# Moving the second user of a shared PSUM bank earlier in TensorE's slot, with longer loops on three other engines

## The diff under test

TensorE's slot gets a new order. Of the two `transpose_probabilities` the second moves behind the first user of `ps_x`; `transpose_out` moves behind `transpose_leaves`; the second `project` moves to the end of the slot (in slot n = 2 it stays ahead, and `transpose_x` follows it at once, ahead of `project_out`). So in slots 0 and 1 the last `values` is followed by a `project` before the next slot begins. VectorE and ScalarE get the orders that answer to it. Their loops and that of GpSimd turn over 14 rows in place of 2, so that they turn twice in place of 14 times; TensorE's stays at one row. No instruction's operands are changed.

```diff
-    FIRST, FIRST_ROW = -1, 2
+    FIRST, FIRST_ROW, ROWS = -1, 2, 14
...
 # TensorE, slot
                 if is_quad(q - V_LAG):
                     attend(q - V_LAG, 1, turn)
-                if n == 0 and is_row(b - 2):
-                    transpose_out(b - 2, turn)
                 if is_quad(q + 1):
                     project(2 * q + 2, turn)
                 if is_quad(q - T_LAG):
                     transpose_probabilities(2 * (q - T_LAG), turn)
-                    transpose_probabilities(2 * (q - T_LAG) + 1, turn)
+                if n == 0 and is_row(b - 1):
+                    transpose_leaves(b - 1, turn)
+                if n == 0 and is_row(b - 2):
+                    transpose_out(b - 2, turn)
                 if q == 0:
                     make_lw()
                     values(0, 0, None)
-                if n == 0 and is_row(b - 1):
-                    transpose_leaves(b - 1, turn)
                 if n == 1 and is_row(b):
                     gate_logits(b, turn)
                 if n == 2 and is_row(b):
                     values(b, 3, turn)
                 if n == 3 and 0 < b + 1 < BATCH:
                     values(b + 1, 0, turn)
-                if is_quad(q + 1):
+                if is_quad(q - T_LAG):
+                    transpose_probabilities(2 * (q - T_LAG) + 1, turn)
+                if n == 2 and is_quad(q + 1):
                     project(2 * q + 3, turn)
+                if n == 2 and is_row(b + 1):
+                    transpose_x(b + 1, turn)
                 if n == 3 and is_row(b - 1):
                     leaves_out(b - 1, turn)
                 if is_quad(q - O_LAG):
...
                 if n == 1 and is_row(b):
                     values(b, 2, turn)
-                if n == 2 and is_row(b + 1):
-                    transpose_x(b + 1, turn)
+                if n != 2 and is_quad(q + 1):
+                    project(2 * q + 3, turn)
...
 # VectorE, slot
-                if n == 3 and 0 < b + 1 < BATCH:
-                    split_xt(b + 1, turn)
                 if is_quad(q):
                     mask_scores(2 * q, turn)
-                if is_quad(q - 1):
-                    invert_totals(2 * q - 1, turn)
-                if is_quad(q):
                     mask_scores(2 * q + 1, turn)
                 if is_quad(q - V_LAG):
                     split_attended(q - V_LAG, 1, turn)
+                if is_quad(q - 1):
+                    invert_totals(2 * q - 1, turn)
+                if is_quad(q - V_LAG):
+                    round_attended(q - V_LAG, turn)
+                if is_quad(q - T_LAG):
+                    keep_transposed(2 * (q - T_LAG), turn)
                 if n == 0 and is_row(b - 2):
                     finish(b - 2, turn)
-                if is_quad(q - T_LAG):
-                    keep_transposed(2 * (q - T_LAG), turn)
-                    keep_transposed(2 * (q - T_LAG) + 1, turn)
+                if n == 0 and is_row(b - 1):
+                    split_leaves(b - 1, turn)
...
+                if is_quad(q - V_LAG):
+                    split_attended(q - V_LAG, 0, turn)
...
-                if n == 0 and is_row(b - 1):
-                    split_leaves(b - 1, turn)
                 if n == 2 and is_row(b):
                     keep_values(b, 3, turn)
                 if n == 3 and 0 < b + 1 < BATCH:
                     keep_values(b + 1, 0, turn)
-                if is_quad(q - V_LAG):
-                    round_attended(q - V_LAG, turn)
-                    split_attended(q - V_LAG, 0, turn)
+                if is_quad(q - T_LAG):
+                    keep_transposed(2 * (q - T_LAG) + 1, turn)
                 if is_quad(q):
                     invert_totals(2 * q, turn)
+                if n == 2 and is_row(b + 1):
+                    split_xt(b + 1, turn)
+                if n < 2 and is_row(b):
+                    keep_values(b, n + 1, turn)
                 if n == 0 and is_row(b + 1) and is_row(b):
                     row_stats(b + 1, turn)
                 if n == 1 and is_row(b + 1):
                     normalize(b + 1, turn)
-                if n < 2 and is_row(b):
-                    keep_values(b, n + 1, turn)
...
-            run(dve, slot, 2)
+            run(dve, slot, ROWS)
 # ScalarE, slot
+                if n == 0 and is_row(b - 1):
+                    round_leaves(b - 1, turn)
                 if is_quad(q + 1):
                     keep_projected(2 * q + 2, turn)
                 if is_quad(q - T_LAG):
                     keep_transposed(2 * (q - T_LAG), turn)
-                    keep_transposed(2 * (q - T_LAG) + 1, turn)
-                if n == 0 and is_row(b - 1):
-                    round_leaves(b - 1, turn)
                 if n == 1 and is_row(b):
                     gates(b, turn)
                 if is_quad(q):
                     exponentials(2 * q + 1, 0, turn)
-                if is_quad(q + 1):
+                if is_quad(q - T_LAG):
+                    keep_transposed(2 * (q - T_LAG) + 1, turn)
+                if n == 2 and is_quad(q + 1):
+                    keep_projected(2 * q + 3, turn)
+                if n == 3 and is_row(b - 1):
+                    keep_sum(b - 1, turn)
+                if n != 2 and is_quad(q + 1):
                     keep_projected(2 * q + 3, turn)
                 if is_quad(q):
                     exponentials(2 * q + 1, 1, turn)
-                if n == 3 and is_row(b - 1):
-                    keep_sum(b - 1, turn)
...
-            run(act, slot, 2)
+            run(act, slot, ROWS)
 # GpSimd
-            run(pool, slot, 2)
+            run(pool, slot, ROWS)
```

More of the change, by code:

```diff
@@ L664, in slot @@
                     split_attended(q - V_LAG, 1, turn)
+                if is_quad(q - 1):
[4 more added lines that the diff above has]
+                    keep_transposed(2 * (q - T_LAG), turn)
                 if n == 0 and is_row(b - 2):
                     finish(b - 2, turn)
-                if is_quad(q - T_LAG):
-                    keep_transposed(2 * (q - T_LAG), turn)
-                    keep_transposed(2 * (q - T_LAG) + 1, turn)
+                if n == 0 and is_row(b - 1):
+                    split_leaves(b - 1, turn)
                 if q == 0:
                     split_weights(wv_hi[:], wv_lo[:], wv_f[:], wv_rounded, wv_split)
+                if is_quad(q - V_LAG):
+                    split_attended(q - V_LAG, 0, turn)
+                if q == 0:
                     keep_values(0, 0, None)
-                if n == 0 and is_row(b - 1):
-                    split_leaves(b - 1, turn)
                 if n == 2 and is_row(b):
@@ L687, in slot @@
                     normalize(b + 1, turn)
-                if n < 2 and is_row(b):
-                    keep_values(b, n + 1, turn)
+                if q == 0:
+                    split_out_weights()
                 if q == 1:
                     split_leaf_weights()
-                if q == 0:
-                    split_out_weights()
             V.memset(rt[:, NODES:LEAVES], 0.0)
```

## The computation

```python
x = residual                                   # (32, 256, 128) f32
xn = (x - mean) / sqrt(var + 1e-5)
# attention, heads of 64
Q, K, V = xn @ W_Q + b_Q, xn @ W_K + b_K, xn @ W_V + b_V
soft = softmax(where(causal, -inf, Q @ K.T) / 8)
attention = concat(soft @ V) @ W_O + b_O
# tree
gate = sigmoid((xn @ Wq.T) @ routers.T)        # 255 inner nodes
leaf_prob = product of g or 1 - g along each path   # 256 leaves
tree = (leaf_prob @ leaf_values) @ Wout_w.T + Wout_b
out = x + attention + tree
```

## The kernel as it stood

| | |
|---|---|
| time, median of 3 runs | 1066.04 us (1065.49 to 1067.27) |
| profiled execution, its own time | 1063.81 us |
| its span in the profile | 1062.0 us |
| TensorE (PE) busy | 987.2 us, 93% |
| ScalarE (ACT) busy | 844.0 us, 79% |
| VectorE (DVE) busy | 796.3 us, 75% |
| GpSimd (POOL) busy | 624.9 us, 59% |
| granted TensorE clock, mean | 0.998 |

### One profiled run, no edit

The page is one execution under the profiler, slowest core; times in us unless marked ns, Lnnn a source line. Parts: engine busy times, 40 slices in busy tenths (PEclk is TensorE's granted clock), DMA queues, the critical chain, the costliest instruction groups (busy, mean ns, idle before and its releaser), DMA issues.

```text
span 1062.0 us, 43539 instructions
## 1 busy us (share of the span) xinstructions
PE 987.2 (93%) x14486; PEld 893.2 (84%) x14486; DVE 796.3 (75%) x3405; ACT 844.0 (79%) x3049; POOL 624.9 (59%) x909
## 2 busy tenths in 40 slices
PE   5899999999999999999999999999999999999997
PEld 4788888888888888889889888888888888898896
DVE  4778777777777777777777777777777877777874
ACT  4878877887787787878778787887887878788883
POOL 2666556566655665655656566655556656566653
PEclk9999999999999999999999999999999999999999
DMA  4000000000000000000000000000000000000000
GB/s 129 7 8 13 11 11 5 6 10 10 11 9 7 5 10 11 11 6 10 6 11 10 11 5 6 11 10 11 5 11 5 10 11 11 6 6 9 6 7 11
DMA packets 23504, 12.46 MB, mean 12 GB/s; under 512 B 4592, under 2 KB 22768, under 8 KB 23408
## 3 DMA queue, kind: packets, MB, share of 16 engines
q1 hardware_dynamic: 23408, 11.55, 4.5%
HBM read 7.35 MB, written 4.19 MB: 11 GB/s over the span
## 4 chain that ended last, share of the span: by engine, by line
PE 57%; DVE 16%; issue 15%; ACT 10%; DVEq 1%; DMA 0%; SPq 0%; ACTq 0%
PE ps_s L346 12%; PE ps_x L396 7%; PE ps_s L333 7%; PE ps_t L287 5%; PE ps_o L396 5%; DVE v_sb L627 4%; ACT p_sb L748 4%; PE ps_w L418 4%; PE ps_t L289 3%; PE ps_t L288 3%; PE ps_x L289 3%; PE ps_x L287 3%; DVE at_hi L633 3%; PE ps_x L288 3%; ACT pt_sb L740 2%
## 5 line engine op out<-in xcount | busy, mean ns | idle before, releaser
L855 POOL TENSOR_TENSOR p_sb<-p_sb,inv 128x256 f32<-128x256 f32 (+1 forms) x512 | 413.1, 828 | 400.9 <-DVE inv L578 398.9
L748 ACT ACTIVATE p_sb<-p_sb,low 128x128 f32<-128x128 f32 (+1 forms) x1024 | 456.4, 452 | 142.5 <-DVE low L587 142.4
L587 DVE CUSTOM_DVE_ANT_0 p_sb<-ps_s,mask 128x128 f32<-128x128 f32 (+1 forms) x1024 | 303.7, 353 | 125.1 <-PE ps_s L333 112.6
L396 PE MATMUL ps_x<-pt_sb,v_sb 64*64 64x64 f32 (+2 forms) x2560 | 189.7, 273 | 46.7 <-DVE v_sb L627 26.9
L396 PEld LDWEIGHTS ps_x<-pt_sb,v_sb 64*64 64x64 f32 x2560 | 146.6, 133 | 81.4 <-issue 79.0
L748 ACT ACTIVATION_READ_ACCUMULATOR p_sb<-p_sb,low 128x1 f32 x1024 | 200.6, 196 | 0.0
L346 PE MATMUL ps_s<-ident,p_sb 128*128 128x128 f32 x1536 | 196.5, 274 | 2.4 <-DVE low L587 2.3
L333 PE MATMUL ps_s<-qk 64*64 64x192 f32 (+3 forms) x4096 | 197.0, 304 | 0.3 <-ACT qk L760 0.3
L396 PE MATMUL ps_o<-pt_sb,v_sb 64*64 64x64 f32 (+2 forms) x2560 | 192.5, 274 | 0.8 <-PE ps_o L396 0.8
L346 PEld LDWEIGHTS ps_s<-ident,p_sb 128*128 128x128 f32 x1536 | 169.7, 140 | 12.0 <-issue 5.5
L287 PE MATMUL ps_t<-xt_hi,wqk_hi 128*128 128x256 f32 x512 | 160.4, 313 | 7.0 <-ACT qk L760 7.0
(11 more groups left out here) (89 smaller groups left out, 1752.3 us busy)
## 6 DMA issues: line engine op xcount, KB each, us to landing
xin<-in_x SPq DMA_DIRECT2D x64, 64.0 KB, 2.3
out<-res SPq DMA_DIRECT2D x64, 64.0 KB, 2.1
wqt<-in_wq_t SPq DMA_DIRECT2D x2, 256.0 KB, 3.1
wkt<-in_wk_t SPq DMA_DIRECT2D x2, 256.0 KB, 4.2
wv_f<-in_wv SPq DMA_DIRECT2D x1, 512.0 KB, 6.0
bv_b<-in_bv SPq DMA_DIRECT2D x1, 512.0 KB, 7.3
wo_f<-in_wo SPq DMA_DIRECT2D x1, 512.0 KB, 3.8
lvt<-in_leaf_values_t SPq DMA_DIRECT2D x1, 128.0 KB, 2.7
```

The costliest lines, as they stand in the source:

```text
L396: last = nc.tensor.matmul(ps_at[j][h * DH:(h + 1) * DH, lo:hi], v_sb[keys, k, col:col + DH], pt_sb[(2 * q + j) % TBUF][keys, h, k * P + lo ...
L587: last = V.tensor_tensor_reduce(p_sb[p % PBUF][:, h, lo:hi], ps_s[p % 2][h][:, lo:hi], mask[:, lo:hi], 1.0, MASKED, ALU.add, ALU.min, low[ ...
L748: last = A.activation(p_sb[p % PBUF][:, h, lo:hi], p_sb[p % PBUF][:, h, lo:hi], ACT.Exp, bias=low[p % LBUF][:, h, t:t + 1], scale=-1.0, ac ...
L855: last = G.tensor_tensor(s[:, :, lo:hi], s[:, :, lo:hi], r[:, :, t:t + 1].to_broadcast([P, 2, hi - lo]), ALU.mult)
```

## Timing with the edit

The edit saved 5.4% of the run time.

The changed kernel takes 1007.5 us (median of 4 runs, 1007.37 to 1009.2) against 1065.76 us: a ratio of 0.9462, with a 95% interval from 0.9436 to 0.9487, so 58 us or 5.4% are gone.

The account below looks back on a forecast made before the run. TensorE was taken to bound the kernel, busy 987.2 of 1062.0 us. The terms gave 1066 - 43.7 - 5 + 6 = 1023 us, and 1021 us with half of the leaves' wait; range 1008 to 1046 us.

Parts of the forecast that it names:

- The hand-over of the shared bank: First `attend` in slots 0, 1 and 3: TensorE's waits for copied values (26.9 us) and split input (16.8 us) go, saving 43.7 us.
- The new tight hand-over: First user of the shared bank, now after six transposes instead of twelve: 0.05 us lost in each of 128 slots, 6 us.
- The loops' turns: Two-row loops: TensorE loses 0.3 to 0.5 us at each of the 12 turns that go, saving 5 us.
- The strongest counter-case of the prediction: First user of each slot: late `round_leaves` and masks cost TensorE 0.45 us in 128 slots, 1075 us; chance of slower 0.09.

## Afterwards

### Why the prediction was right in direction and too small in size

The main cause of the measured 58 us is the new order of the slots, not the longer loops: the new orders with the old two-row loops took 1005.8 us against 1065.1 us, as fast as the full change (1007.5 us against 1065.8 us). The order does two things. It takes TensorE's waits at the shared bank away (43.7 us before, 0.5 us after), and it lengthens VectorE's pause at a row's end, in which a loop's turn then costs 0.26 us in place of 1.66.

**The hand-over of the shared bank: right.** The prediction said that TensorE's waits for VectorE at the first `attend` of a slot, the product of probabilities and values (26.9 us for the copied values, 16.8 us for the split input) would go, since a projection or a `project_out` now lies between. After the change 0.5 us of these 43.7 us are left. They were 1.41 us for each of 31 rows, and a row without a loop turn is 31.53 - 30.17 = 1.36 us shorter.

**The new tight hand-over: right in kind, too dear.** Six transposes in place of twelve ahead of the first user were expected to cost 0.05 us a slot, 6 us. Measured were 2.4 us in all (0.8 us in 4 waits, 1.6 us in 2). The estimate of the two times was good: VectorE's copy starts 0.96 us behind the projection's first matmul in both kernels (509.38 - 508.42 and 516.42 - 515.46), and the bank comes free 0.14 us ahead of its user, where the prediction had 0.1 us. The 0.05 us a slot set against that margin had no row behind it, and in nearly all slots nothing was lost.

**The loops' turns: the step that failed.** The prediction put a turn of the two-row loops, a jump back of VectorE's, ScalarE's and GpSimd's programs, at 0.3 to 0.5 us, "TensorE runs on over most of it", and booked 5 us for the 12 turns that go. Row lengths show 33.19 us with a turn and 31.53 us without, 1.66 us a turn. With the loops lengthened to 14 rows and the old orders kept, the kernel took 1048.1 us, 17 us less; with VectorE's loop alone lengthened it took 1047.1 us, so it is VectorE's turn that costs. At such a turn in the kernel before, VectorE's masks start 1.5 us late (a pause of 2.97 us in place of 1.49), and ScalarE and GpSimd, which had 2.61 and 2.65 us of idle time, both wait for VectorE; TensorE's transposes and its users of the shared bank come last. No row of the prediction priced what TensorE loses at a turn. Its waits would not have shown all of it either: a turn leaves 0.2 us here and there, and 1.03 us hides in TensorE's busy time, which rises from 30.11 to 31.14 us in a row with a turn while the work is the same.

**What carried that term: not what the prediction thought.** It gave the saving to the longer loops. But in the new order the two-row loops' turns cost 0.26 us each (30.35 us against 30.09 us), since VectorE has a pause of 2.54 us at the row's end and the turn needs little more (2.59 to 2.84 us). So the order itself recovers 13 x (1.66 - 0.26) = 18 us. That this is a matter of where the turn lies, and not of the new order as such, is shown by the same kernel with the loops of VectorE, ScalarE and GpSimd shifted by two slots, to a place where VectorE has no pause: 1030.8 us, 25 us slower, with 2.24 us for a turn (rows of 32.35 against 30.11 us). VectorE stands idle for 1.80 us at one such turn and waits for nothing that the profile shows.

**The sum by the runs.** It closes on the kernel with the new orders and the old two-row loops, whose rows are the most even. A row without a turn takes 30.09 us there, 1.44 less than before; over the 29 rows from row 2 on that is 42 us. The 13 turns bring 18 us and the end of the pipeline behind the last such row 2 us. The first rows give back 2.5 us (the instruction that ends row 2's statistics on GpSimd starts at 58.00 us, before at 55.52 us), with one wait of 4.7 us for ScalarE's tanh among them. That makes 59 us, and the two profiled spans differ by 58.3 us (1062.0 and 1003.7). Beside the forecast's terms, the turns brought 18 us where 5 were booked, and the tight hand-over cost about 2 us where 6 were.

**The longer loops, in the new order: nothing.** 1007.5 us with 14 rows and 1005.8 us with 2 are ratios of 0.9462 (0.9436 to 0.9487) and 0.9441 (0.9425 to 0.9457) to the kernel before, which overlap. Twelve turns at 0.26 us would be worth 3 us. The trace of the changed kernel shows what eats them: ten of its rows without a turn take about 30.4 us in place of 30.1 (why stays open), and its one turn in the middle costs 31.68 - 30.17 = 1.5 us, and not on VectorE. ScalarE and GpSimd stand there (idle us in brackets; `low` was ready 1.6 us earlier):

```profile
507.24 0.40 ACT L753 ACTIVATE p_sb<-p_sb,low 128x128 f32<-128x128 f32 x1 [1.53 <-DVE low L590]
```
```profile
505.80 1.61 POOL L863 TENSOR_TENSOR p_sb<-p_sb,inv 128x256 f32<-128x256 f32 x2 [1.75 <-issue]
```

**The parts hold one another up.** The strongest counter-case of the prediction was late copies at the first user of each slot, 1075 us. It shows in one slot of four, and only for half a change: with the second projection put back where it was, and everything else new, the kernel took 1070 us. Of that loss 20.2 us were waits for a late copy at a first user (VectorE's order makes the masks and the copy of slot 2 late), 22.0 us waits for ScalarE at the projections' own bank, and 10.9 us the old wait for the copied values. With only the second transposes put back it took 1034.3 us, and 19.0 us of the loss were waits at the other shared bank, `ps_w`, where the transposes had covered VectorE's addition between `transpose_out` and `project_out`. The rest of that loss, 8 us, goes with VectorE's normalising of the next row, which took 2.17 us in place of 1.32 and made the masks of slot 2 late; why it took longer stays open.

### What to carry to other kernels

Price a recurring disturbance, such as a loop's turn, by the length of whole periods with it and without it, not by the bottleneck engine's waits: a late operand also stretches what is recorded as busy time. When an order is changed on the bottleneck engine, look at where it leaves pauses on the other engines, and put their loops' turns into the longest one; here the same turn cost 0.26 us or 2.24 us by its place alone. Between two writers of a shared PSUM bank put at least as much independent work as the copy takes, and count every bank, since work that covers one hand-over may be covering another.

### What the runs showed of the hardware

A turn of a loop stops an engine far longer than one instruction takes, 0.29 us for VectorE's mask: with the turn moved to where VectorE had no pause, it stood idle for 1.57 to 1.89 us at each of 13 turns. In the old order VectorE's pause at a turn was 2.97 to 3.20 us with two rows in the loop. With 14 rows it was 3.36 us at the one turn of the run with all three loops lengthened, and 3.19 us with VectorE's alone, which is no clear difference:

```profile
525.44 0.29 DVE L587 CUSTOM_DVE_ANT_0 p_sb<-ps_s,mask 128x128 f32<-128x128 f32 x1 [3.36 <-PE ps_s L333]
```

ScalarE and GpSimd do differ. In the new order ScalarE's two-row turn left it idle for at most 0.3 us and GpSimd's was not seen; at the same place the one 14-row turn held ScalarE for 1.53 us and GpSimd for 1.75 us. For these two a turn of the long body was dearer, and only rarer. The Trainium skill, in "Runtime: NRT & Kernel Launch", section "Instruction fetch mechanics", says that instructions are prefetched in sequence and that a taken branch to a page outside the window has to fetch its target first. That fits their dearer turn with the longer body; no run here separates the fetch from the branch itself.
